# A first stage in units of 512 tokens with three units in flight, on one core

## The edit

The stage is rewritten in eight units of 512 tokens, unrolled. In step s unit s is normalized, projected and convolved (A), unit s-1 is taken through dt, the scan and the gate (B), and unit s-2 through the rest of the output projection, the second norm and the Fourier product (C); there are ten steps. The odd unit of a batch takes over the last three columns of the convolution (tails) and the last state of the even one. Most buffers are doubled, PSUM is used in eight single banks, and X is loaded by units. The bias rows of all heads are one product of 16 rows, which one DMA writes 128 times over. Each group of weights has its own semaphore. The second normalization goes from VectorE to ScalarE, and the statistics of the first norm are taken unit by unit. The Fourier matrix is formed within the first step. The diff, with the helpers that only carry the old operations to one unit left out:

```diff
-        wide = [ctx.enter_context(nc.psum_tensor(f"wide{i}", [P, 2 * CH], F32)) for i in range(3)]
+        xc_p = [ctx.enter_context(nc.psum_tensor(f"xc_p{i}", [P, CH], F32)) for i in range(2)]
+        zb_p = [ctx.enter_context(nc.psum_tensor(f"zb_p{i}", [P, CH], F32)) for i in range(2)]
+        out_p = [ctx.enter_context(nc.psum_tensor(f"out_p{i}", [P, CH], F32)) for i in range(2)]
         narrow = [ctx.enter_context(nc.psum_tensor(f"narrow{i}", [P, CH], F32)) for i in range(2)]
...
         @block.sync
         def _(sp):
+            load_x(0)
+            for part in range(2):
+                cols = slice(part * DI, (part + 1) * DI)
+                sp.dma_start(w_in[:, :, cols], a["w_in"][:, :, cols]).then_inc(s_wi[part], 16)
+            sp.dma_start(ident[:], a["ident"]).then_inc(s_id, 16)
...
+            load_x(1)
+            for q in range(4):
+                sp.dma_start(w_x[:, :, 32 * q:32 * q + 32], a["w_x"]).then_inc(s_ws, 16)
...
+            sp.dma_start(dft[:], a["dft"]).then_inc(s_wf, 16)
+            sp.dma_start(wf[:], a["wf"]).then_inc(s_wf, 16)
+            sp.dma_start(w_out[:], a["w_out"]).then_inc(s_ws, 16)
...
+            for u in range(2, UNITS_M):
+                load_x(u)
+            sp.wait_ge(s_bc, 1)
+            sp.dma_start(bias_rows[0:NH * P * BIAS_W].rearrange("(h p m) -> h p m", h=NH, p=P),
+                         row_of_head[:, :].unsqueeze(1).broadcast_to([NH, P, BIAS_W])).then_inc(s_bs, 16)
...
         @block.gpsimd
+            for s in range(STEPS):
+                A, B, C, N = s, s - 1, s - 2, s + 1
+                decay(B)
+                norm2(C)
+                gated(B, 0)
+                gated(B, 1)
+                fourier_bias(C)
+                norm1(N + 1)
+                carry(N)
+                gated(B, 2)
...
         @block.tensor
+            pe.wait_ge(s_id, 64)
+            pe.matmul(out_p[0][0:NH, 0:BIAS_W], emb[:], hot[:], start=True, stop=True).then_inc(s_fp, 1)
+            turn1(0)
+            for s in range(STEPS):
+                A, B, C, N = s, s - 1, s - 2, s + 1
+                dt_of(B, 0)
+                dt_of(B, 1)
+                out_of(C, 2)
+                dt_of(B, 2)
+                dt_of(B, 3)
+                xc_of(A, 0)
+                xc_of(A, 1)
+                out_of(C, 3)
+                z_of(A, 0)
+                z_of(A, 1)
+                b_of(B, 0)
+                b_of(B, 1)
+                xc_of(A, 2)
+                xc_of(A, 3)
+                if s == 0:
+                    pe.wait_ge(s_bc, 1)
+                    fourier_at()
+                out_of(B, 0)
+                out_of(B, 1)
+                turn2(C)
+                z_of(A, 2)
+                z_of(A, 3)
+                b_of(B, 2)
+                b_of(B, 3)
+                fourier(C)
+                turn1(N)
+                if s == 0:
+                    pe.wait_ge(s_ws, 16 * 8)
+                    fourier_matrix()
+                xp_of(A)
...
         @block.scalar
+            for s in range(STEPS):
+                A, B, C, N = s, s - 1, s - 2, s + 1
+                for c in range(NC_):
+                    dt_exp(B, c)
...
+                own_tap(A, 0)
+                own_tap(A, 1)
+                for c in range(NC_):
+                    dt_ln(B, c)
+                gate_of(A, 0)
+                gate_of(A, 1)
+                silu_u(A, 0)
+                silu_u(A, 1)
+                own_tap(A, 2)
+                own_tap(A, 3)
...
+                normalize2(C)
+                gate_of(A, 2)
+                gate_of(A, 3)
+                high2(C)
+                silu_u(A, 2)
+                silu_u(A, 3)
+                normalize1(N)
+                high1(N)
...
+                xp_high(A)
...
         @block.vector
+            for s in range(STEPS):
+                A, B, C, N = s, s - 1, s - 2, s + 1
...
+                clamp(B)
+                conv(A, 0)
+                residual1(C)
+                states(B, 0)
+                conv(A, 1)
...
+                low2(C)
+                states(B, 1)
+                gated(B)
+                residual2(C)
+                low1(N)
...
+                xp_low(A)
+                stats1_of(N + 1)
```

The two helpers of VectorE that work on two channel blocks in turn:

```diff
+            def conv(u, pair):
...
+                for k in range(NCONV - 1):
+                    back = NCONV - 1 - k
+                    for c in both:
...
+                        nc.vector.scalar_tensor_tensor(x[:, c, back:], xc_p[c % 2][:, 0:UT - back], conv_w[:, c, k:k + 1],
+                                                       x[:, c, back:], ALU.mult, ALU.add).then_inc(taps[k], 1)
...
+            def states(u, pair):
...
+                for c in both:
...
+                    nc.vector.tensor_tensor(ub[c % 2][:], zb_of("b", u, c)[:], x[:, c, :], ALU.mult).then_inc(s_ub, 1)
+                for c in both:
...
+                    first = state[:, c, UT - 1:UT] if odd(u) else 0.0
+                    nc.vector.tensor_tensor_scan(state[:, c, :], dec[:, c, :], ub[c % 2][:], first, ALU.mult,
+                                                 ALU.add).then_inc(s_scan, 1)
+                for c in both:
...
+                    nc.vector.scalar_tensor_tensor(ub[c % 2][:], x[:, c, :], d_par[:, c:c + 1], state[:, c, :],
+                                                   ALU.mult, ALU.add).then_inc(s_y, 1)
```

More of the change, by code:

```diff
@@ L59, in split3, with __init__, bank, before @@
     return pe.matmul(out, lhs[1], rhs[0], start=False, stop=stop)
+UT = CH
+UNITS_M = BATCH * SEQ // UT
+TT = UT // P
+class Turns:
+    def __init__(self, order):
+        self.order = order
+        self.place = {who: n for n, who in enumerate(order)}
+    def bank(self, who):
+        return self.place[who] % 2
+    def before(self, who):
+        n = self.place[who] - 2
+        return self.order[n] if n >= 0 else None
+def live(u):
+    return 0 <= u < UNITS_M
 def mamba_and_fourier(nc, X, bias_rows, sorted_x, a):
@@ L113, in mamba_and_fourier @@
-        ub = sb("ub", [P, SEQ])
-        hs = [sb("hs", [P, SEQ]), w_in[:, 0, :]]
-        xp = sb("xp", [P, SEQ], F32R)
+        stats2 = sb("stats", [P, NT, 6])
+        mv2 = sb("mv", [P, NT, 2])
+        veps2 = sb("veps", [P, NT])
+        rstd2 = sb("rstd", [P, NT])
+        shift2 = sb("shift2", [P, NT])
+        xn1 = [sb(f"xn1{i}", [P, TT, DM]) for i in range(2)]
+        xn2 = sb("xn", [P, TT, DM])
+        xt1 = [[sb(f"xt1_{n}{i}", [P, DK, UT], F32R) for n in ("hi", "lo")] for i in range(2)]
@@ new lines, in mamba_and_fourier @@
+        xt2 = [sb(f"xt2_{n}", [P, DK, UT], F32R) for n in ("hi", "lo")]
+        u_all = [sb(f"u{i}", [P, NC_, UT]) for i in range(2)]
+        gate_all = [sb(f"gate{i}", [P, NC_, UT]) for i in range(2)]
+        dec = sb("dec", [P, NC_, UT])
+        state = sb("state", [P, NC_, UT])
+        ub = [sb(f"ub{i}", [P, UT]) for i in range(2)]
+        xp = sb("xp", [P, UT], F32R)
+        tails = sb("tails", [P, NC_, NCONV - 1])
+        carried = sb("carried", [P, NC_, NCONV - 1])
+        carry_1 = sb("carry_1", [P, NC_, NCONV - 2])
@@ L135, in mamba_and_fourier @@
[L135 to L140, removed]
+        s_id = sem("ident_loaded")
+        s_x = [sem(f"x_loaded{u}") for u in range(UNITS_M)]
+        s_wi = [sem(f"w_in_loaded{i}") for i in range(2)]
+        s_ws = sem("small_weights_loaded")
+        s_wd = sem("padded_weights_loaded")
+        s_wf = sem("fourier_weights_loaded")
@@ new lines, in mamba_and_fourier @@
+        s_n2 = sem("normalized2")
+        s_t2 = sem("turned2_ready")
+        s_hi2 = sem("xt2_high_ready")
+        s_lo2 = sem("xt2_low_ready")
+        s_f = sem("fourier_ready")
+        s_fb = sem("fourier_bias_added")
+        s_fa = sem("second_residual_added")
+        s_pass = sem("waits_passed")
+        STEPS = UNITS_M + 2
+        zb_turns, narrow_turns = [], []
+        for s in range(STEPS):
+            A, B, C = s, s - 1, s - 2
+            zb_turns += [("dt", B, c) for c in range(NC_)]
+            zb_turns += [("z", A, 0), ("z", A, 1), ("b", B, 0), ("b", B, 1)]
+            zb_turns += [("z", A, 2), ("z", A, 3), ("b", B, 2), ("b", B, 3)]
+            narrow_turns += [("t2", C, 0), ("t2", C, 1), ("f", C, 0), ("f", C, 1), ("w", A, 0)]
@@ L218, in _ @@
[L218 to L223, removed]
+                sp.dma_start(w_bp[32 * q + NST:32 * q + 2 * NST, :], a["w_bp"]).then_inc(s_wd, 16)
@@ L241, in _ @@
[L241 to L258, removed]
+            nc.gpsimd.memset(half[:], -0.5).then_inc(s_set, 1)
@@ L260, in _ @@
         @block.tensor
         def _(pe):
[L262 to L270, removed]
-                    out = wide[part][:, o * CH:o * CH + DM]
-                    terms = [(part, 0), (1 - part, 2 if part else 1)]
-                    for n, (w, f) in enumerate(terms):
-                        for k in range(DK):
-                            last = pe.matmul(out, wf[:, w, k, o * P:(o + 1) * P], dft[:, f, k, :],
```

(270 more changed lines are left out.)

579 lines of the change are left out of this document (267 added, 312 removed).

## The program it belongs to

```python
x = x + mamba(layernorm(x))      # first layer
x = x + fourier(layernorm(x))    # second layer: real(ifft(fft(x) @ w)) + bias
x = x + attention(layernorm(x))  # third layer: 16 heads, bias = rel_emb[bucket(i - j)], causal
x = x + experts(layernorm(x))    # fourth layer: the best of 8 experts for each token

def mamba(x):                                # 512 inner channels, 4 taps, 16 state inputs
    xc, z = split(x @ W_in)
    u = silu(causal_conv4(xc, conv_w))       # along the tokens, each channel by itself
    dt_raw, B_raw = split(u @ W_x)
    dt = clip(softplus(dt_raw @ W_dt + b_dt), 1e-4, 1.0)
    ub = u * (B_raw @ W_Bp)
    h[t] = h[t-1] * (1 - dt[t]) + ub[t]      # scan along the tokens
    return ((h + D_param * u) * silu(z)) @ W_out
```

## Baseline

| | us |
|---|---|
| time, median of 3 runs | 2384.96 (2381.73 to 2387.63) |
| span of the profiled execution | 2379.1 |
| TensorE busy in the span | 1960.6 (82%) |
| VectorE busy | 1494.2 (63%) |
| ScalarE busy | 1232.4 (52%) |
| GpSimd busy | 659.1 (28%) |

### Its profile

One profiled execution on the slowest core, in us unless ns is written; L12 is line 12 of the kernel. 1 busy time (PEld: TensorE's weight loads), 2 busy tenths in 40 slices (PEclk: granted clock), 3 DMA queues, 4 the chain that ended last, 5 costly groups with the idle time before them and its releaser, 6 DMA issues. The chain is left out here.

```text
span 2379.1 us, 40695 instructions
## 1 busy us (share of the span) xinstructions
PE 1960.6 (82%) x10738; PEld 1609.2 (68%) x10739; DVE 1494.2 (63%) x3450; ACT 1232.4 (52%) x2773; POOL 659.1 (28%) x765
## 2 busy tenths in 40 slices
PE   7787685469899889999889989889989870999991
PEld 4465473358778777778777778778778640888881
DVE  5566676347778877777877777877778753122212
ACT  2533422147667666667666667667667630233330
POOL 1112222223332332332332332332332315000005
PEclk9797897589999999999999999999999985999996
DMA  8000000042422422422422432432422205333225
GB/s 274 0 0 0 0 0 0 24 98 50 98 71 45 99 71 47 99 71 45 98 72 47 95 71 48 95 72 49 98 71 45 45 4 189 102 104 114 87 85 153
DMA packets 87254, 168.42 MB, mean 71 GB/s; under 512 B 18839, under 2 KB 62648, under 8 KB 85688
## 3 DMA queue, kind: packets, MB, share of 16 engines
q1 hardware_dynamic: 72648, 152.83, 24.9%
q0 software_dynamic: 3072, 8.39, 1.1%
q10 hardware_dynamic: 11376, 5.41, 0.9%
HBM read 134.21 MB, written 21.89 MB: 66 GB/s over the span
## 5 line engine op out<-in xcount | busy, mean ns | idle before, releaser
L898 POOL TENSOR_SCALAR probs<-probs,recip 128x128 f32<-128x128 f32 (+7 forms) x512 | 383.7, 751 | 930.8 <-DVE recip L1128 930.2
L1036 ACT ACTIVATE probs<-scores,low 128x128 f32<-128x128 f32 (+7 forms) x512 | 381.7, 746 | 138.5 <-DVE low L1123 78.1
L1123 DVE CUSTOM_DVE_ANT_0 scores<-scores,near 128x128 f32<-128x128 f32 (+7 forms) x512 | 390.2, 762 | 12.9 <-PE scores L951 6.1
L1044 ACT CAST pt_hi<-turned 128x512 fp32r<-128x512 f32 (+2 forms) x640 | 333.3, 521 | 120.1 <-PE turned L961 109.9
L1133 DVE TENSOR_TENSOR pt_lo<-turned,pt_hi 128x512 fp32r<-128x512 f32 (+2 forms) x640 | 385.2, 607 | 12.4 <-ACT pt_hi L1044 9.5
L961 PE MATMUL turned<-ident,probs 128*128 128x128 f32 x2304 | 383.3, 275 | 7.3 <-DVE pt_lo L1133 6.8
L980 PE MATMUL outs<-pt_hi,v 128*128 128x512 f32 (+2 forms) x640 | 283.6, 443 | 84.1 <-DVE o_t L1139 55.5
L961 PEld LDWEIGHTS turned<-ident,probs 128*128 128x128 f32 x2304 | 285.0, 141 | 60.3 <-DVE pt_lo L1133 18.7
L950 PE MATMUL scores<-k_hi,q 128*128 128x512 f32 (+2 forms) x768 | 285.4, 372 | 23.5 <-issue 14.7
L951 PE MATMUL scores<-k_lo,q 128*128 128x512 f32 (+2 forms) x768 | 264.9, 353 | 0.0
L981 PE MATMUL outs<-pt_lo,v 128*128 128x512 f32 (+2 forms) x640 | 235.8, 368 | 0.0
(11 more groups left out here) (223 smaller groups left out, 3556.5 us busy)
## 6 DMA issues: line engine op xcount, KB each, us to landing
weights<-in_w_moe SPq DMA_DIRECT2D x41, 2048.0 KB
k_hi<-k_hi SPq DMA_DIRECT2D x96, 256.0 KB, 2.9
k_lo<-k_lo SPq DMA_DIRECT2D x96, 256.0 KB, 4.3
w_raw<-in_w_qkv SPq DMA_DIRECT2D x16, 768.0 KB, 4.5
near<-bias_rows SPq DMA_DIRECT2D x64, 128.0 KB, 2.1
q_swap<-q SPq DMA_DIRECT2D x32, 256.0 KB, 4.9
q<-q SPq DMA_DIRECT2D x32, 256.0 KB, 4.2
q<-q_swap SPq DMA_DIRECT2D x32, 256.0 KB, 3.0
```

The costliest lines, as they stand in the source:

```text
L898: nc.gpsimd.tensor_scalar(rows[:], rows[:], recip[:, n:n + 1], 1.0, ALU.mult, ALU.mult).then_inc(s_nm, 1)
L1036: nc.scalar.activation(probs[g][r][:], scores[n % 2][:, 0:width], ACT.Exp, bias=low[:, n:n + 1], scale=-1.0, accum_out=total[:, n:n + 1]). ...
L1044: nc.scalar.copy(hi[:, cols], turned[m % 2][:, out]).then_inc(s_th, 1)
L1123: nc.vector.tensor_tensor_reduce(cols, cols, near[n // NB][:, SEQ - width:], 1.0, 3.0e38, ALU.add, ALU.min, low[:, n:n + 1]).then_inc(s_lo ...
```

## Measured

Change in run time: +0.76%.

The kernel after takes 2399.51 us (median, 2397.82 to 2403.43) against 2383.35 us of the kernel before beside it: a ratio of 1.0076, with a 95% interval of 1.0062 to 1.0091. The change makes the kernel slower by 0.8%.

What follows compares the result with a forecast made beforehand. It built each first-stage step on VectorE's work: 32 us plus 7 of waits, 39 us. The stage sums to 53 + 273 + 22 + 18 = 366 us, 65 us earlier, later stages unchanged, giving 2319 us, range 2278 to 2358.

Steps and rivals of the forecast that it cites:

- a stage that ends at 366 us: First stage: 53 + 273 + 22 + 18 = 366 us instead of 431.5, 65 us earlier.
- later stages that take as long as before: Stages behind the first: they keep their code, so the 65 us gained in the first stage carry through.
- The front of the sum: First stage's start: first projection at 17 us, 37 us earlier; second step near 53 us, as the Fourier matrix comes between.
- the wait within a step: First stage, each step: in-order queues still meet (w_x product, exponential, clamp; second transposes, low parts), 7 us added.
- 32 us of VectorE's work: First stage, each step: 29.4 us for 512 tokens, about 2 us for halving, first-norm statistics in, second normalization to ScalarE.
- the two draining steps: End of the first stage: the last two steps, put at 22 and 18 us.
- the way to a slower kernel: First stage: fixed queue orders make three units wait for one another, step 54 us, about 2425 us; chance of slower 0.05.
- the halving of the operations: VectorE in the first stage: two halves cost 87 ns more than one whole, about 2 us a unit.

## Review

### Why the prediction was wrong

The prediction was 2319 us, 65 us faster, from a stage that ends at 366 us and later stages that take as long as before. The kernel got 16 us slower, and two steps of that reasoning failed. In the traces 69 us of the miss lie in the first stage, which ends at 435.2 us, and 16 us in the attention behind it.

**The main cause: the fixed queue orders give the early start back.** With the change the first stage ends 2.9 us later than without it (435.2 against 432.3 us), although its first projection starts 40 us earlier. The front of the sum was right: the second step was put at 53 us and begins at 50.2 us. The term that was mis-sized is the wait within a step. The prediction took 32 us of VectorE's work and 7 us of waits, 39 us a step, 273 us for seven. Measured are 28.9 us of work and 19.0 us of waits, 47.9 us a step and 335.6 us for seven, 63 us too many; the two draining steps took 49.4 us instead of 40. What had been named as the way to a slower kernel, that the queue orders make the units wait for one another, is what happened, only not as far as 54 us.

Two readings of the prediction were off besides. It built the step on VectorE's work, but TensorE has more: 34.3 us a step at a granted clock of 0.86, so that a step of 39 us would have left TensorE under 5 us of idle time at that clock. And it priced the halving of the operations at 87 ns from a subtraction of 512 columns set against a tap of the convolution of 1023; the taps themselves cost 2 x 743 - 1283 = 203 ns more in two halves. That did no harm, since VectorE's work stayed below its 32 us.

**About half of the extra waiting is the place of two lines.** In GpSimd's queue the third gate product of one unit stands behind the norm of a later unit, which needs the statistics that VectorE takes last in the step. So its input lies ready for 13 us, the output product that needs it comes late, and the product for dt stands behind that one in TensorE's queue. With the gate product moved ahead of the norm and nothing else changed the kernel took 2379.55 us, 0.9999 of the kernel before (0.9983 to 1.0014), and the stage ended at 410.1 us: one line's place cost 25 us of the stage and about 18 us of the time. With ScalarE's rounding of the second transposes also moved ahead of two gates that wait for later products it took 2372.21 us, 0.9968 (0.9952 to 0.9984), the stage ending at 401.5 us. The two moves take back 34 of the 63 us. A step is then still 43.1 us, of which TensorE works 32.7. What holds the rest was not tried: VectorE still waits for the second transposes (23.2 us in a stretch of 252 us) and for the product with w_x (21.6 us), and the draining steps did not get shorter (49.3 us).

**The second step that failed: that the later stages take as long because their code is the same.** The attention took 1468.9 us in the trace instead of 1452.6. That is 16.3 us of the traced difference of 19.6 us. It is not when it starts: with 2.8 us of memsets ahead of the attention the kernel before took 0.9999 of its time (0.9981 to 1.0017), and in the kernel after with the gate product moved the attention began 25 us earlier and took 1468.3 us. It depends on where its code lies in the engines' streams, which the unrolled first stage moved on. ScalarE alone has 288 instructions more ahead of the attention. With 288 empty instructions at the head of ScalarE's stream, where it waits anyway, the kernel before took 1.0030 (1.0013 to 1.0047) of its time and fetched 116 packets of instructions in place of 97; a cast that had started 0.09 us after its predecessor started 1.90 us after it, waiting for nothing that the profile shows. With the attention's code in the kernel after moved on by 96, 14 and 67 instructions on ScalarE, VectorE and GpSimd, the packets fell from 123 to 103, the attention in the trace to 1456.6 us, and the time from 1.0076 (1.0062 to 1.0091) to 1.0040 (1.0023 to 1.0058) of the kernel before. So about 0.36%, 9 us, of the slowdown is the place of code that the change never touched; the two intervals are only just apart, so the size is rough.

The Trainium skill, Runtime: NRT & Kernel Launch, Instruction fetch mechanics, has it that a taken branch whose target is outside the present window of pages stops the engine until the target has been fetched. The trace agrees so far as it shows packets of instructions arriving (four in 5 us) where ScalarE stands still for 1.57 us, and none at the same place of the kernel before; which branch it was no run shows. The same section of the Trainium skill has refills in blocks of 16 KiB. In the trace after, the packets of this queue are of about 8 KB (123 packets, 1.01 MB) and those of a second queue of instructions of about 16 KB (65 packets, 1.06 MB); whether two of the smaller make one such block no run shows.

**What stays open.** The kernel after with the code moved is still 0.40% above the kernel before: its stage ends about as late as without the move (434.2 us), and its attention is 4.0 us longer in the one trace, which is within what single executions scatter. TensorE's code was not moved back, and the place of the buffers was not looked at. TensorE was busy 12.6 us longer in the attention for the same 7402 records, at a granted clock of 0.95 instead of 0.96; how much of that follows from the pauses of the other engines and how much comes by itself was not separated.

### What to carry to other kernels

In a software pipeline over several units, write down for each queue what the instruction at its head waits for: a unit's work that others need soon must not stand behind a later unit's work that waits for the end of the step. One such line cost 25 us of the first stage here, and about 18 us of the time. The sum of an engine's busy times bounds a step from below only, and the bound is that of the busiest engine; here VectorE's 28.9 us and TensorE's 34.3 us of work became a step of 47.9. After a change in the amount of code, compare the untouched loops too, with the number of instruction packets and the idle times that end in "issue", before the new stage is judged.

### What the runs showed of the hardware

A program took 0.30% longer (1.0013 to 1.0047) when 288 empty instructions stood ahead of its unchanged code in ScalarE's stream, at a moment at which that engine waited for weights anyway. It fetched 116 packets of instructions instead of 97, and a cast whose inputs were there started after a pause of 1.71 us, which the profile shows as "issue". In the kernel after, the same cast paused for 1.57 us. There the profile put the pause down to a transpose, although the transposes that the cast reads had ended at 1028.5 us and it started at 1031.0.
